# Typed messages made for every node ahead of the sums, and 640 instead of 704 destinations summed from gathered rows

### What does this kernel compute?

```python
etypes = jnp.argmax(edge_feat, axis=1)          # 4 types
src, dst = (edge_index[0], edge_index[1])
h = node_feat
for _ in range(N_STEPS):                        # 4 steps
    trans = jnp.einsum('nd,tod->tno', h, W_edge) + b_edge[:, None, :]
    msg = trans[etypes, src]
    a = jax.ops.segment_sum(msg, dst, num_segments=N)
    h = _gru_cell(a, h, W_ih, W_hh, b_ih, b_hh)
```

### Which lines change?

The second network is turned around. The messages of all four types are now made first, for every node, out of the transposed state (make): one product of a block of 128 nodes with one to four edge weights, 512 output columns a group, which ScalarE and VectorE split into f16 halves. These typed rows (four for each node) are kept in SBUF and stored to DRAM. The dense products then accumulate all types of a chunk in one PSUM bank, and VectorE alone takes the result out, scaled and with the bias; the edge weights are divided by a bound beforehand, and the scales multiply it back. The gathers fetch rows that already have their type, so the one-hot matrix is 32 columns wide instead of 128 and is the stationary operand, four products side by side in TensorE's columns; a second small product adds the four strips. 640 destinations (20 windows) go this way and 2496 through the dense products. The groups of the next step are made between the dense products of the last chunk, where their node's state is ready, and the rest in join. The loops over steps are unrolled. The first step's rows, formerly split in the layer norm from its own output, are made by 25 groups ahead of the first dense product. What the build and the first network do for this (scaled weights, the one-hot matrices in four calls instead of 22, one more unit of counts kept in DRAM) is left out below but for its core.

```diff
 GROUPS = P // H
-U0 = 38
+U0 = 39
...
 AWAY = 8192
-HOT_WORDS = 6400
+HOT_WORDS = 1792
+LAST_AT = 23 * P
...
+                nc.vector.scalar_tensor_tensor(out=away_row[:, :, :], in0=away_src[:, :, :], scalar=float(T), in1=away_typ[:, :, :],
+                                               op0=ALU.mult, op1=ALU.add).then_inc(chain, 1)
                 nc.vector.tensor_scalar(away_in[:, :, :], away_rel[:, :, :], 0.0, None, ALU.is_ge).then_inc(chain, 1)
-                nc.vector.scalar_tensor_tensor(out=away_key[:, :, :], in0=away_typ[:, :, :], scalar=float(OW), in1=away_rel[:, :, :],
-                                               op0=ALU.mult, op1=ALU.add).then_inc(chain, 1)
+                nc.vector.tensor_reduce(keep.stack[:, :], keep.ident[:, :].rearrange("p (j i) -> p i j", i=OW), AX.X, ALU.add).then_inc(chain, 1)
...
-                nc.vector.tensor_tensor(keep.hot[:, i0:i1, :, :], cells[:, :].unsqueeze(1).unsqueeze(1).broadcast_to((P, n, NT, P)),
-                                        key.unsqueeze(3).broadcast_to((P, n, NT, P)), ALU.is_equal, saturate=False)
+                nc.vector.tensor_tensor(keep.hot[:, i0:i1, :, :], cells[:, :].unsqueeze(1).unsqueeze(1).broadcast_to((P, n, NT, OW)),
+                                        key.unsqueeze(3).broadcast_to((P, n, NT, OW)), ALU.is_equal, saturate=False)
...
-                for q, b0, n in groups:
-                    dve.wait_ge(hi_ready, q + 1)
-                    nc.vector.scalar_tensor_tensor(out=keep.halves[:, 0, b0:b0 + n, 1, :], in0=keep.x_nm[:, b0:b0 + n, :], scalar=SPLIT,
-                                                   in1=keep.halves[:, 0, b0:b0 + n, 0, :], op0=ALU.mult, op1=ALU.subtract
-                                                   ).then_inc(lo_ready, 1)
             if scratch is not None:
                 nc.vector.memset(ones[:, :], 1.0)
                 nc.vector.tensor_reduce(sums[:, :], keep.excess[:, :], AX.X, ALU.add).then_inc(counted, 1)
...
-                for q, b0, n in groups:
-                    act.wait_ge(normed, q + 1)
-                    nc.scalar.activation(keep.halves[:, 0, b0:b0 + n, 0, :], keep.x_nm[:, b0:b0 + n, :], ACT.Copy, scale=SPLIT).then_inc(hi_ready, 1)
-                    if scratch is not None:
-                        w = chunk_width(q)
-                        act.wait_ge(bias_done, q + 1)
...
+                for q, b0, n in groups if packed else ():
+                    w = chunk_width(q)
+                    act.wait_ge(bias_done, q + 1)
+                    nc.scalar.activation(keep.a_bias[:, q * CH:q * CH + w], bias_ps[:, q % 2, 0:w], ACT.Copy).then_inc(bias_left, 1)
...
@@ -1521,26 +1525,93 @@
 
 
 FULL = 4
-REST = -(-(NB - FULL * CH // P) // (NCH - FULL)) * P
 
 
 def chunk_at(c):
 
-    if not isinstance(c, int) or c < FULL:
+    if c < FULL:
         return c * CH, CH
-    at = FULL * CH + (c - FULL) * REST
-    return at, min(REST, NPAD - at)
-
-
+    if c == FULL:
+        return c * CH, OFF0 - c * CH
+    return (OFF0, LAST_AT - OFF0) if c < NCH - 1 else (LAST_AT, NPAD - LAST_AT)
+
+
+SEQUENCE = {0: 0, 1: 1, 2: 2, 3: 3, 5: 4, 4: 5, 6: 6}
...
+ASIDE_AT = (OFF0 + P - 1) // P
+ASIDE_BLOCKS = LAST_AT // P - ASIDE_AT
+KNOWN = list(range(4 * FULL)) + list(range(ASIDE_AT, LAST_AT // P))
+FRESH = list(range(4 * FULL, ASIDE_AT)) + list(range(LAST_AT // P, NB))
+
+LATER = ([(b0, 4, 0, 1) for b0 in (0, 4, 8)]
+         + [(b0, 4, 1, 1) for b0 in (0, 4, 8)] + [(12, 4, 0, 1), (12, 4, 1, 1)]
+         + [(b0, 4, 2, 1) for b0 in (0, 4, 8, 12)] + [(ASIDE_AT, ASIDE_BLOCKS, t, 1) for t in range(3)]
+         + [(b0, 4, 3, 1) for b0 in (0, 4, 8, 12)] + [(ASIDE_AT, ASIDE_BLOCKS, 3, 1)]
+         + [(b, 1, 0, T) for b in FRESH])
+DURING = {0: (0, 0), 1: (0, 3), 2: (3, 8), 3: (8, 15)}
+HELD, NEWEST = 15, 20
+assert sorted((b, t) for b0, nb, t0, nt in LATER for b in range(b0, b0 + nb) for t in range(t0, t0 + nt)
+                                   ) == [(b, t) for b in range(NB) for t in range(T)]
+
+WINDOWS_AFTER = {(0, 3): (0,), (1, 0): (1,), (1, 1): (2,), (1, 2): (3, 4), (1, 3): (5,), (2, 0): (6,), (2, 1): (7,), (2, 2): (8,),
+                 (2, 3): (9,), (3, 0): (10,), (3, 1): (11,), (3, 2): (12,), (3, 3): (13,), (4, 0): (14,), (4, 1): (15,),
+                 (4, 2): (16, 17), (4, 3): (18,)}
+WINDOWS_LAST = (19,)
+assert [w for at in sorted(WINDOWS_AFTER) for w in WINDOWS_AFTER[at]] + list(WINDOWS_LAST) == list(range(NOW))
...
+            def load(g, t):
+
+                if g < STEPS * DENSE:
+                    sp.wait_ge(tile_done, (g - 1) * T + t + 1)
+                    load_tile(sp, keep, scratch, g % DENSE, t)
+
+            def store(s, i):
+
+                b0, nb, t0, nt = group_of(s, i)
+                n = block_rows(b0)
+                sp.wait_ge(lo_done, made_group(s, i) + 1)
+                to = scratch.rows[s % 2].rearrange("(b p t) f -> p b t f", p=P, t=T)[0:n, b0:b0 + nb, t0:t0 + nt, :]
+                sp.dma_start(to, halves[0:n, b0:b0 + nb, t0:t0 + nt, :, :].rearrange("p b t i d -> p b t (i d)")).then_inc(rows_out, 16)
...
+            for s in range(STEPS):
+                for c in range(DENSE):
                     for t in range(T):
-                        load(s, 1, t)
...
+                        load(s * DENSE + c + 1, t)
+                        if c == DENSE - 1 and s + 1 < STEPS:
+                            for i in range(*DURING[t]):
+                                store(s + 1, i)
+                if s + 1 < STEPS:
+                    for i in range(HELD, len(LATER)):
+                        store(s + 1, i)
...
-                        for t in range(NT):
-                            row = keep.away_rows[:, t * OW + w:t * OW + w + 1]
-                            nc.gpsimd.indirect_dma_start(fetched[:, w % FILL, t, :], None, scratch.halves[parity],
-                                                         bass.IndirectOffsetOnAxis(ap=row, axis=0)).then_inc(fetched_in[w % FILL], 16)
...
+            nc.gpsimd.memset(halves[UD:P, NB - 1, :, :, :], 0.0).then_inc(last_clear, 1)
+            for s in range(STEPS):
+                pool.wait_ge(rows_out, groups_before(s + 1) * 16)
+                for w in range(NOW):
+                    n = s * NOW + w
+                    if n >= FILL:
+                        pool.wait_ge(strip_done, n - FILL + 1)
+                    for k in range(NT):
+                        row = keep.away_rows[:, k * OW + w:k * OW + w + 1]
+                        nc.gpsimd.indirect_dma_start(fetched[:, n % FILL, k, :], None, scratch.rows[s % 2][0:NPAD * T, :],
+                                                     bass.IndirectOffsetOnAxis(ap=row, axis=0)).then_inc(fetched_in[n % FILL], 16)
 
...
+            def make(s, i):
+
+                k = made_group(s, i)
+                b0, nb, t0, nt = group_of(s, i)
+                if k >= 2:
+                    pe.wait_ge(lo_done, k - 1)
+                if s:
+                    pe.wait_ge(h_done, max(units_before(s - 1, b0 + j) for j in range(nb)))
+                    if k % 2:
+                        pe.wait_ge(a_ready, s * DENSE - (1 if i < HELD else 0))
+                to = group_ps(s, i)
+                for j in range(nb):
+                    at = (b0 + j) * P
+                    last = nc.tensor.matmul(to[:, j * nt * D:(j + 1) * nt * D], keep.xt[:, at:at + block_rows(b0)],
+                                            keep.wet[:, t0:t0 + nt, :].rearrange("p t d -> p (t d)"), start=True, stop=True)
+                last.then_inc(y_done, 1)
+
+            def tile(s, c, t, blocks):
+
+                g, w = s * DENSE + c, chunk_at(c)[1]
+                pe.wait_ge(tile_in[t], 16 * (g + 1))
+                if t == 0:
+                    if g >= 2:
+                        pe.wait_ge(a_ready, g - 1)
+                    if c == 0 and s:
+                        pe.wait_ge(lo_done, made_group(s, HELD))
+                    if c == 1:
+                        pe.wait_ge(lo_done, groups_before(s + 1))
+                if c == 0:
+                    pe.wait_ge(lo_done, max(made_before(s, b, t) for b in blocks))
+                first, final = (0, 0), (T - 1, FRESH[-1] if s and c == 0 else NB - 1)
+                for b in blocks:
+                    for i in range(2):
+                        last = nc.tensor.matmul(near_ps[:, g % 2, 0:w], halves[:, b, t, i, :], ring8[:, t, 0:w // UD, b, :],
+                                                start=((t, b) == first and i == 0), stop=((t, b) == final and i == 1))
+                if blocks[-1] == NB - 1:
+                    last.then_inc(tile_done, 1)
+
+            def gates(s, c):
+
+                n, w = unit_at(s, c), chunk_at(c)[1]
+                if c < DENSE:
+                    pe.wait_ge(a_ready, s * DENSE + c + 1)
+                    a = a_sb[:, 0:w]
                 else:
```

(204 more changed lines are left out.)

552 lines of the change are left out of this document (178 added, 374 removed).

### What did one profiled run look like?

The page is one execution under the profiler, slowest core; times in us unless marked ns, Lnnn a source line. Parts: engine busy times, 40 slices in busy tenths (PEclk is TensorE's granted clock), DMA queues, the critical chain, the costliest instruction groups (busy, mean ns, idle before and its releaser), DMA issues. The chain is left out here.

```text
span 1756.8 us, 27203 instructions
## 1 busy us (share of the span) xinstructions
PE 1515.8 (86%) x11113; PEld 866.2 (49%) x11113; DVE 470.8 (27%) x957; ACT 434.9 (25%) x606; POOL 832.6 (47%) x890
## 2 busy tenths in 40 slices
PE   3677768999899999958999995999999599999943
PEld 3465645555444545534445553444555344444632
DVE  7879994343501101100101120110112010011105
ACT  1778865555201101101001110110111010011101
POOL 3111070000266655624776563377757337765740
PEclk9878768999699999979999997999999799999976
DMA  5445540000565445515455452455545345554211
GB/s 131 172 180 223 211 157 16 2 2 4 200 198 165 157 148 161 174 21 190 128 182 181 129 168 71 146 165 173 193 132 159 80 144 165 171 165 132 78 32 38
DMA packets 142145, 234.67 MB, mean 134 GB/s; under 512 B 19542, under 2 KB 122967, under 8 KB 142020
## 3 DMA queue, kind: packets, MB, share of 16 engines
q1 hardware_dynamic: 113022, 177.12, 29.6%
q0 software_dynamic: 25856, 52.96, 11.1%
q10 hardware_dynamic: 3142, 2.80, 0.6%
HBM read 182.30 MB, written 40.48 MB: 127 GB/s over the span
## 5 line engine op out<-in xcount | busy, mean ns | idle before, releaser
L1693 POOL DMA_INDIRECT fetched<-halves_rows,away_rows x792 | 758.0, 957 | 671.5 <-issue 431.6
L1770 PE MATMUL near_ps<-ring,halves 128*128 128x512 fp8e4 (+1 forms) x4000 | 843.7, 371 | 6.3 <-issue 4.0
L1770 PEld LDWEIGHTS near_ps<-ring,halves 128*128 128x128 f16 x4000 | 390.8, 98 | 427.0 <-issue 19.8
L1865 ACT ACTIVATE near<-near_ps 128x512 f32<-128x512 f32 (+1 forms) x80 | 45.4, 576 | 673.1 <-PE near_ps L1770 447.1
L1954 DVE TENSOR_TENSOR a_sb<-a_ps,a_bias 128x512 f32<-128x512 f32 (+2 forms) x28 | 17.4, 623 | 646.8 <-PE a_ps L1715 646.7
L1751 PE MATMUL t_ps<-hot_words,fetched 128*128 128x128 fp8e4 x1584 | 107.8, 229 | 95.3 <-DMA fetched<-halves_rows,away_rows 95.3
L825 PE MATMUL win_ps<-where,which 128*128 128x125 fp8e4 (+1 forms) x1568 | 120.5, 235 | 64.2 <-ACT unit L568 40.4
L568 ACT ACTIVATE unit<-win_ps 128x1000 uint16<-128x1000 f32 (+1 forms) x196 | 153.2, 891 | 31.5 <-PE win_ps L825 20.5
L1751 PEld LDWEIGHTS t_ps<-hot_words,fetched 128*128 128x128 f16 x1584 | 101.2, 103 | 118.9 <-issue 114.1
L825 PEld LDWEIGHTS win_ps<-where,which 128*128 128x128 fp8e4 x1568 | 102.5, 112 | 83.2 <-ACT unit L568 42.3
L1961 DVE SCALAR_TENSOR_TENSOR u_sb<-hn_ps,b_hh,r_sb 128x512 f32<-128x512 f32 (+2 forms) x28 | 19.2, 684 | 339.5 <-ACT r_sb L1883 339.5
(11 more groups left out here) (261 smaller groups left out, 975.3 us busy)
## 6 DMA issues: line engine op xcount, KB each, us to landing
ring<-adjacency SPq DMA_DIRECT2D x64, 1600.0 KB, 7.4
adjacency<-unit SPq DMA_DIRECT2D x38, 800.0 KB, 3.4
ring<-adjacency SPq DMA_DIRECT2D x16, 1200.0 KB, 6.0
fetched<-halves_rows,away_rows POOLq DMA_INDIRECT x792
adj<-unit SPq DMA_DIRECT2D x49, 200.0 KB, 3.5
halves_rows<-halves SPq DMA_DIRECT2D x21, 256.0 KB, 5.6
halves_rows<-halves SPq DMA_DIRECT2D x9, 192.0 KB, 3.3
adj<-in_edge_attr SPq DMA_DIRECT2D x2, 686.0 KB
```

Source lines behind the costliest of these rows:

```text
L1693: nc.gpsimd.indirect_dma_start(fetched[:, w % FILL, t, :], None, scratch.halves[parity], bass.IndirectOffsetOnAxis(ap=row, axis=0)).then_i ...
L1770: last = nc.tensor.matmul(near_ps[:, t % 2, 0:w], keep.halves[:, parity, b, i, :], ring8[:, t, 0:w // UD, b, :], start=(b == 0 and i == 0) ...
```

### How fast was the old version?

| | |
|---|---|
| median of 3 runs | 1766.6 us |
| profiled execution | 1758.42 us, span 1756.8 us |
| TensorE busy | 1515.8 us (86% of the span) |
| VectorE, ScalarE busy | 470.8 us, 434.9 us |
| GpSimd busy | 832.6 us, of it 758.0 in the 792 gathers |
| dense products of the second network | TensorE 843.7 us |
| second network, first to last gather issued | 470.4 to 1700.0 us |

### Did it help?

New time over old: 0.933, so faster.

The changed kernel takes 1645.9 us (median of 4 runs, 1644.1 to 1648.5) against 1764.1 us before: ratio 0.933, 95% interval 0.9305 to 0.9357, 118 us faster. The forecast was 1694 us with a range of 1635 to 1745. The profiled execution's span fell from 1756.8 to 1646.5 us.

What follows compares the result with a forecast made beforehand. The prediction took the gathers, not TensorE alone, to hold the second network. About 97 us saved over four steps against +25 for the first step's groups gave net -72, so 1694 us, 8 in 10 between 1635 and 1745.

Steps and rivals of the forecast that it cites:

- the second network is held by the gathers: Second network before: GpSimd's 249 us of gathers plus waits give 319 us a step, so not TensorE alone limits it.
- 180 gathers instead of 198: GpSimd's gathers in a step of the second network: 227 us after the change, about 249 before.
- 48 us boundary: GpSimd's wait at a step boundary for new rows in DRAM: 48 us after the change, 42 before.
- each waits for the other a little, 290 to 292 a step: Second network, GpSimd and TensorE: 290 to 292 us a step against 315, saving 24 in each of four, about 97.
- TensorE's own sum: TensorE's work in a step of the second network: 281 us after the change, some 290 before.
- dense products, 64 columns more: TensorE in a second-network step: dense products grow by 64 of 2432 columns, +5 us.
- gathered products: TensorE in a second-network step: two windows fewer and four products side by side, 27 to about 11 us, -16.
- transposes gone: TensorE in a second-network step: the transposes go, about -4 us.
- making the messages, where a step has it: TensorE in a second-network step: as many columns as the edge-weight products, in 128-column pieces with weight loads, about +6 us.
- 27 to about 11 us a step for the gathered products, four side by side: TensorE in the second network: two windows fewer and products four side by side, -16 us a step.
- The first step's messages: Before the first dense product and gather: 25 groups at about 1.3 us each, less layer-norm splitting, +25 us.
- The way to a slower kernel that the prediction named: Late-step chain and extra stores slow gathers: boundary 42 to 80 us, start 45, about 1785 us; slower by over 0.5%: 0.09.

### Why the prediction had the direction right, the size too small and the limit wrong

**The main cause of the gain is that TensorE no longer waits for gathered rows at the end of a step, and it comes from the order in which the windows are taken, not from the number of gathers.** The kernel before took its 22 windows in bunches: the last six all behind the last dense product of a step. GpSimd had gathered ahead only as far as its four buffers went, stood idle with them full, and started on the last two windows when TensorE had nothing else to do; 18 gathers at 1.25 us are 22.5 us in each of four steps, and of the 95.3 us that TensorE waited for rows 85.7 were waits for these two windows. The changed kernel takes a window or two behind each tile of dense products and has one left for the stretch between two steps, where it has other products to do; it waits for no rows. With six buffers instead of four and the same gathers and products, the kernel before fell from 1764.4 to 1685.9 us, by 78 us where the change gained 118; with the last six windows of the changed kernel put back into a bunch it rose by 77.

**Step "the second network is held by the gathers", wrong.** The prediction added up GpSimd's step (249 us of gathers, 42 of boundary, 28 of waits for TensorE), found about the length of the step and called GpSimd the limit. But the 28 us in that sum are GpSimd waiting for TensorE, slack and not work; an engine whose pass sets the length of the step has none. Leaving out one gather in nine, 27 us a step of GpSimd's work, gave only 20 us in the whole kernel before, and nothing in the changed kernel (1645.9 us both times). With the old 22 windows put back the changed kernel took 1646.8 us against 1645.9: 13.5 us of waits for rows and 5.5 of gathered products came back, and 19.8 of dense products went. So TensorE's waits went, as forecast, but not because the pass got shorter: "180 gathers instead of 198" was worth nothing net, and the 48 us boundary put against it, measured at 54.6, cost nothing.

**Step "each waits for the other a little, 290 to 292 a step", too high.** It put 10 us of waits a step on TensorE's own sum of 281. The changed kernel's four steps, each up to its last update of the state (stretch, length, busy time of TensorE, its weight loads, VectorE, ScalarE, GpSimd; then granted clock, DMA share and GB/s):

```profile
507.90:788.10 280.20, 279.64 (x1663) 144.38 (x1663) 43.62 (x80) 30.91 (x61) 172.00 (x180) 1.00 0.57 176
788.10:1068.60 280.50, 279.39 (x1649) 143.51 (x1648) 46.98 (x84) 32.62 (x65) 171.28 (x180) 1.00 0.59 180
1068.60:1349.30 280.70, 279.43 (x1649) 143.51 (x1648) 46.94 (x84) 32.61 (x65) 171.54 (x180) 1.00 0.58 180
1349.30:1616.00 266.70, 258.53 (x1471) 124.21 (x1469) 34.23 (x64) 21.46 (x45) 171.25 (x180) 0.98 0.47 146
```

On average that is 277.0 us a step, of it 274.2 busy and 2.8 idle, 14 less than 291. Of these, 7.2 are waits that didn't come. The other 6.8 were counted twice: making the messages costs 27.1 us a step, and only three of the four steps hold such a part (each makes the next one's messages, the last makes none). The first step's are made ahead, and the prediction priced them there (+25) and in the step's sum as well. So the saving a step was 36.4 us, not 24: -97 was forecast for the four steps and -145.8 came.

**TensorE's own sum, right in total, by terms that cancel.** Forecast were 281 us for a step that makes messages; measured are (1097.0 + 27.1) / 4 = 281.0. That it fits so well is luck: the step before was 287.6 us busy (1150.3 / 4) and not 290, and the change took off 6.6 and not 9. The terms, a step:

| term | forecast | measured |
|---|---|---|
| dense products, 64 columns more | +5 | +6.9 (843.7 to 871.3 us in all) |
| gathered products | -16 | -11.1 (107.8 to 39.3 us, with 24.2 for the second small product, which was not priced) |
| transposes gone | -4 | -3.6 |
| making the messages, where a step has it | +6 | +4.7 (22.5 to 27.1 us) |
| products of the gates | not priced | +1.1 (153.8 to 158.2 us in all) |
| overlap of products of different lines | not priced | -4.5 |

The last row is a remainder. The busy times by line add up to 1209.6 us before and 1174.4 after, more than the 1150.3 and 1097.0 us in which TensorE was busy, because products of different lines overlap in the records: by 59.3 us before and 77.4 after. What made this overlap grow was not isolated.

Part of the fall in busy time fits the clock. In the kernel before, four windows (72 products) took 4.18 us, and after the wait of 11.15 us that followed them, one window (18 products) took 2.08, twice as much for each product. The granted clock was 0.95 over the four steps, and 0.63 from 1055 to 1085 us, where the waits are; in the changed kernel it was 1.00. A dense product took up to 634 ns before and at most 390 after, at a median of 379 in both. Two runs show the size, as they change the waits and not the products: with six buffers TensorE's busy time in the four steps fell from 1150.3 to 1143.2 us, at a granted clock of 0.99, and with the changed kernel's last six windows in a bunch it rose from 1097.0 to 1105.6, at 0.97. So some 7 to 9 us of the gain are busy time that came with the waits, in step with the clock; that the clock makes all of it was not shown. The stretch of the waits in the kernel before, with the granted clock third from the end:

```profile
1055.00:1085.00 30.00, 8.45 (x111) 7.87 (x110) 0.00 (x0) 1.09 (x2) 16.97 (x18) 0.63 0.40 96
```

TensorE was busy for 8.5 us of these 30, and 0.63 of full speed is a mixture of its two levels, 1.2 and 2.4 GHz. Of this clock the Trainium skill, "TensorE: Matmul & The Clock Gate", Part 1, says that the throttled state is the default, 1.2 GHz, and that activity lifts it to 2.4 GHz. The trace agrees: the clock is low where TensorE stood idle for most of the time.

**Step "27 to about 11 us a step for the gathered products, four side by side", right in pace, with a cost left out.** They took 9.8 us a step, and the second small product that adds the four strips 6.1 more. Put one after the other, in one strip, the products cost 64.5 ns each instead of 27.3, and the kernel took 1718.7 us, 73 more. Against the kernel before the gain is less: that one paid 68 ns for a product with 128 by 128 stationary values, 107.8 us in all, and the changed kernel with one strip paid 92.9 us and 30.8 for the small products. So 32-column matrices gain on this term only through the four strips. The trace has 64.5 / 27.3 = 2.4 times for four products of 128 columns side by side, with their weight loads. The same page of the Trainium skill, "TensorE: Matmul & The Clock Gate", "Why this matters for your kernels", gives 2.38 times for three of 512 columns with 32-column stationary matrices.

**The first step's messages, cost right in pace, low in sum.** Forecast 1.3 us for each of the 25 groups, less what leaves the layer norm: +25 us. Measured 33.4 us from the first made group to the first dense product, 1.34 each, and the first dense product 36.3 us later. Of that, 5.6 lie before the first tiles of counts are loaded (437.7 and 443.4 us). The kernel before with six buffers, with the same first part, showed 443.6, and the four variants of the changed kernel 438.8 to 443.8, so that is scatter and no cost of the change. So 30.7 belongs to the change, and the layer norm gave back 2.7, where the forecast took 7.5.

**The way to a slower kernel that the prediction named, not seen.** It wanted a chain of product, copy, split and store late in each step to slow the gathers, with the boundary at 80 us. The boundary did grow, from between 41 and 44 us to 54.6, but TensorE had the next step's dense products to do meanwhile and waited for no rows. With 22 windows in the changed kernel the boundary was 29 to 36 us, so some 20 to 25 us of the 54.6 are GpSimd having finished early. That the gathers themselves slow down with four times the rows in DRAM was not seen: 944 ns each, 0.3 us apart, before and after.

**What the main cause leaves.** With six buffers alone the kernel before was at 1685.9 us, 40 us above the changed kernel. Its four steps took 1175.4 us and those of the changed kernel 1108.1, 67 less: 46 in which TensorE is busy and 21 in which it is idle. Against that the first dense product comes 30 us later. These 67 us weren't divided further by runs on that kernel.

### What carries over to other kernels?

When two engines' sums both come near the length of a step, the sums don't say which is the limit; ask of each wait what the other engine was doing at its start. A producer that stood idle with full buffers just before its consumer runs dry is not slow: the consumer takes its input in bunches longer than the buffers. Spread the takes over the work that doesn't need them, or add as many buffers as the bunch is longer (here two, worth 78 us), before making the producer's work less. And a producer's idle time that shrinks when work is added to it, as 201 to 132 us here, shows that it is led by the other engine.

### What did the runs show of the hardware that was not expected?

- A gather of 128 rows of 512 bytes held GpSimd for 944 ns and the next followed 0.30 us later, whether the table in DRAM had one row a node or four, while DMA moved 141 or 171 GB/s in the stretch.
- Products of a 128 by 32 stationary matrix with 128 moving columns, each with a weight load of its own, cost 27.3 ns each four side by side and 64.5 ns in one strip, hardly less than the 68 ns of a full 128 by 128 one with 128 columns before the change.
- Float32 products of 128 by 128 with 128 columns show as two instructions of about 275 ns each, and eight of them (a group of 512 columns) took 1.05 us, against 0.92 us for one product of 448 columns in two instructions, both at a granted clock of 1.00: here small pieces cost little when they follow each other.
- In a stretch of 30 us with two waits of 11 and 10 us the granted clock was 0.63. After the first of them, 18 products of 128 by 128 with 128 columns took 2.08 us, where 72 of them had taken 4.18 just before it: the products behind a wait cost twice as much each.
